# A graph layer's prologue rebuilt: logits from unnormed rows, one root for two scales, a split graph product, and coefficients gathered by DMA

**Trace summary.** One profiled execution on the slowest core, in us unless ns is written; L12 is line 12 of the kernel. 1 busy time (PEld: TensorE's weight loads), 2 busy tenths in 40 slices (PEclk: granted clock), 3 DMA queues, 4 the chain that ended last, 5 costly groups with the idle time before them and its releaser, 6 DMA issues.

```text
span 441.1 us, 7545 instructions
## 1 busy us (share of the span) xinstructions
PE 397.1 (90%) x2673; PEld 242.0 (55%) x2676; DVE 212.3 (48%) x546; ACT 120.5 (27%) x181; POOL 127.6 (29%) x227
## 2 busy tenths in 40 slices
PE   0979879999999999599599999797599999989997
PEld 0547735445447454344344554343388888858885
DVE  4977754943322233222221232217797654586663
ACT  1513623122121221111111221124234535403330
POOL 2000069910004535546455455001592000000000
PEclk9998669999998999989879999899789999999999
DMA  8999947999999999999999999999696744000001
GB/s 248 328 408 409 275 122 276 343 391 382 409 408 407 400 399 402 405 398 403 399 401 402 401 400 397 413 409 386 246 415 215 282 131 156 0 1 1 1 0 48
DMA packets 42208, 131.39 MB, mean 298 GB/s; under 512 B 9568, under 2 KB 9568, under 8 KB 41504
## 3 DMA queue, kind: packets, MB, share of 16 engines
q1 hardware_dynamic: 35696, 125.33, 74.6%
q0 software_dynamic: 5440, 4.34, 4.1%
q10 hardware_dynamic: 1040, 1.30, 1.3%
HBM read 126.08 MB, written 4.87 MB: 297 GB/s over the span
## 4 chain that ended last, share of the span: by engine, by line
PE 65%; SPq 13%; DVE 8%; DMA 8%; issue 3%; ACT 1%; DVEq 0%
PE ps L1184 15%; PE ps L1148 7%; PE ps L1147 7%; PE ps L1146 7%; PE ps L1198 6%; PE ps L1157 6%; SPq L309 5%; DMA ring<-in_L_ffn_w_dram 4%; DMA ring<-in_L_gnn_bases_dram 4%; PE ps L1208 3%; SPq L303 3%; SPq L301 2%; SPq L326 2%; PE ps L1063 2%; PE ps L1369 1%
## 5 line engine op out<-in xcount | busy, mean ns | idle before, releaser
L1184 PE MATMUL ps<-ring,pair_arena 128*64 128x512 f32 (+1 forms) x512 | 100.0, 660 | 13.2 <-DMA ring<-in_L_ffn_w_dram 12.6
L1184 PEld LDWEIGHTS ps<-ring,pair_arena 128*64 128x64 f32 (+1 forms) x512 | 28.2, 135 | 71.4 <-issue 70.1
L877 DVE SCALAR_TENSOR_TENSOR pair_arena<-ps,slot_weight,pair_arena 128x256 f32<-128x256 f32 x26 | 12.6, 483 | 105.1 <-ACT pair_arena L557 105.1
L471 POOL DMA_INDIRECT cell_table<-csum_now,idx_now x34 | 53.4, 1570 | 9.3 <-issue 9.1
L1157 PEld LDWEIGHTS ps<-pair_arena 128*128 128x128 bf16 x624 | 37.3, 117 | 20.5 <-issue 20.4
L1198 PE MATMUL ps<-ring,pair_arena 128*64 128x512 f32 (+1 forms) x256 | 47.9, 598 | 0.0
L557 ACT ACTIVATE pair_arena<-ps 128x256 f32<-128x256 f32 x26 | 10.0, 383 | 128.0 <-PE ps L1184 128.0
L1146 PE MATMUL ps<-split_units,split_arena 128*128 128x512 f32 x112 | 43.6, 389 | 0.0
L1147 PE MATMUL ps<-split_units,split_arena 128*128 128x512 f32 x112 | 43.6, 389 | 0.0
L1148 PE MATMUL ps<-split_units,split_arena 128*128 128x512 f32 x112 | 43.6, 389 | 0.0
L1157 PE MATMUL ps<-pair_arena 128*128 128x128 bf16 x624 | 41.3, 224 | 2.3 <-DVE pair_arena L807 2.3
(11 more groups left out here) (256 smaller groups left out, 518.9 us busy)
## 6 DMA issues: line engine op xcount, KB each, us to landing
ring<-in_L_ffn_w_dram SPq DMA_DIRECT2D x192, 512.0 KB, 13.5
ring<-in_L_gnn_bases_dram SPq DMA_DIRECT2D x16, 512.0 KB, 10.6
ring<-in_L_ffn_W_dram SPq DMA_DIRECT2D x16, 512.0 KB, 4.8
cell_table<-prologue_constants SPq DMA_DIRECT2D x16, 256.5 KB, 13.7
areg<-cell_table POOLq DMA_DIRECT2D x1, 2048.0 KB, 9.4
extra<-cell_table POOLq DMA_DIRECT2D x1, 2048.0 KB, 13.5
extra<-in_L_ffn_w_dram SPq DMA_DIRECT2D x3, 512.0 KB, 15.2
pair_arena<-in_L_gnn_weight_dram SPq DMA_DIRECT2D x1, 1024.0 KB, 6.6
```

Source lines behind the costliest of these rows:

```text
L471: gp.indirect_dma_start(out=tables[odd], out_offset=bass.IndirectOffsetOnAxis(ap=idx_now[:, odd:odd + 1], axis=0), in_=csum_now[:, odd], i ...
L1184: last = mm(ps[rows, 2, :], xg[:, k, rows], w13.rearrange("p (a k m) -> p a k m", a=2, k=K)[:, :, k, :], start=k == 0, stop=k == K - 1)
```

**Timings so far.**

| what | value |
|---|---|
| median of 3 runs | 440.58 us (438.42 to 442.84) |
| the profiled execution | 442.82 us, span 441.1 us |
| TensorE matmuls | 397.1 us, 90% of the span |
| VectorE / ScalarE / GpSimd | 212.3 / 120.5 / 127.6 us |
| memory traffic | 126.08 MB read, 4.87 MB written: 297 GB/s over the span |
| moved in 60 to 70 us / 70 to 80 us | 64 GB/s / 384 GB/s |

**Computes.**

```python
def ln(x): return (x - mean(x)) / sqrt(var(x) + 1e-5)          # over the 512 columns

# 1. graph convolution
adj = zeros(256, 256); adj[src, dst] = 1; adj[dst, src] = 1; adj = adj + eye
dinv = 1 / sqrt(adj.sum(1))
x = x + (dinv[:, None] * adj * dinv[None, :]) @ (ln(x) @ weight) + bias
# 2. mixture of experts: E = 64, groups of 8, 4 groups and 8 experts kept for each row
scores = sigmoid(ln(x) @ gate_w.T); idx = grouped_top8(scores + gate_b)
w = scores[idx] / sum(scores[idx]) * 2.5
x = x + sum_k w_k * (silu(ln(x) @ w1[k]) * (ln(x) @ w3[k])) @ w2[k]
# 3. relational graph layer: 32 relations in 8 bases
weight_r = sum_b w_comp[r, b] * bases[b]
x = x + segment_sum((ln(x) @ weight_r)[etype, src] * edge_weight, dst) + h_bias
# 4. each row by one of 8 matrices, chosen by the bin of its first normed column
x = x + ln(x) @ W[bin(ln(x)[:, 0])]
```

**Modification.** In the prologue, h becomes x minus its mean, and the norm's scale is folded into the scale of y0; the roots of the degree and of degree times variance are taken in one ScalarE call, with one Newton round behind it. ScalarE makes 16 of the 34 source one-hots, and both products with the first weight stand behind the counting. The graph product runs on y0 split into a high and a low part. The gate's logits are made from transposed x itself and from gate rows with their mean taken off; the norm enters as the scale of the sigmoid. The relation coefficients, which were a product of one-hots, are gathered by 34 indirect transfers on GpSimd, 11 early and 23 behind the first rest of h. Slot weights come behind the expert sort; ranks are kept one higher, against an iota from one; four of the nine groups of key rows move into the first units. The later norms use a root of ScalarE and one Newton round as well; the table additions move from GpSimd to VectorE, the split of matrix 0 behind the transposes, and the overflow experts' weights get a place of their own.

```diff
-            sp.dma_start(xcur[:, :, :], x.rearrange("(t p) d -> p t d", p=P)).then_inc(s_x, 16)
+            sp.dma_start(xcur[:, 0, :], x[0:P, :]).then_inc(s_x, 16)
+            sp.dma_start(xcur[:, 1, :], x[P:2 * P, :]).then_inc(s_x1, 16)
+            sp.wait_ge(s_edges, 32)
             sp.dma_start(w0_sb, w0.rearrange("(p k) o -> p k o", k=K)).then_inc(s_w0, 16)
...
-            sp.wait_ge(s_tabsum, B)
...
+            def gather_coefs(c):
+
+                gp.indirect_dma_start(out=coef[:, c, :], out_offset=None, in_=w_comp,
+                                      in_offset=bass.IndirectOffsetOnAxis(ap=rel_i[:, c:c + 1], axis=0)).then_inc(s_coefg, 16)
+
+            pool.wait_ge(s_rel, 16)
+            for c in range(EC // 3):
+                gather_coefs(c)
...
             pool.wait_ge(s_ohread, EC)
+            pool.wait_ge(s_h1, T)
+            pool.wait_ge(s_h1st, 1)
+            gp.tensor_tensor(h_r, h[:, :, :], hb[:, 0], ALU.subtract).then_inc(s_rest, 1)
+            for c in range(EC // 3, EC):
+                gather_coefs(c)
+
...
+            def src_onehots(i):
+
+                at = FROM + i * GROUP
+                for c in range(at, at + GROUP):
+                    last = sc.activation(S1[:, c, :], iota_n[:, :], ACT.Square, bias=nsrc[:, c:c + 1])
+                last.then_inc(s_sqs, 1)
+                act.wait_ge(s_sqs, i + 1)
+                sc.activation(S1[:, at:at + GROUP, :], S1[:, at:at + GROUP, :], ACT.Relu, bias=ones[:, 0:1],
+                              scale=-1.0).then_inc(s_src1, 1)
...
+            act.wait_ge(s_qv, 1)
+            sc.activation(q_root[:, :], q_v[:, :], ACT.Sqrt).then_inc(s_qroot, 1)
+            act.wait_ge(s_ysc, 1)
+            for t in range(T):
+                act.wait_ge(s_y0, t + 1)
+                sc.activation(y0[:, 0, t, :], ps[:, t, :], ACT.Copy, scale=yscale[:, t:t + 1]).then_inc(s_y0hi, 1)
...
+            def root_out(n):
+                act.wait_ge(s_var, n)
+                sc.activation(root[:, :], nw_v[:, :], ACT.Sqrt).then_inc(s_root, 1)
...
+            for t in range(T):
+                act.wait_ge(s_hT, t + 1)
+                sc.copy(hT[:, :, t * P:(t + 1) * P],
+                        ps[:, 2 + t, :].rearrange("p (k n) -> p k n", k=K)).then_inc(s_hTsb, 1)
+            root_out(1)
+            sc.activation(warm[:, :], ones[:, 0:1], ACT.Sigmoid)
+            act.wait_ge(s_rstd, 1)
+            for t in range(T):
+                act.wait_ge(s_logit, t + 1)
+                sc.activation(scores[:, t, :], ps[:, 4 + t, 0:E], ACT.Sigmoid,
+                              scale=rstd[:, t:t + 1]).then_inc(s_score, 1)
...
+            sc.activation(warm[:, :], ones[:, 0:1], ACT.Sqrt)
+            root_out(2)
             act.wait_ge(s_h2T, 1)
-            sc.copy(hT3[:, 0], ps[:, 6:8, :].rearrange("p a (k n) -> p (a k) n", k=2)).then_inc(s_h2Tsb, 1)
+            sc.copy(hT3[:, 0, 0:2], ps[:, 6, :].rearrange("p (k n) -> p k n", k=2)).then_inc(s_h2Thi, 1)
...
-            def rsqrt(out_, in_, add):
-
-                link(v_.tensor_scalar(nw_v[:, :], in_, add, None, ALU.add))
-                link(v_.tensor_scalar(nw_i[:, :], nw_v[:, :].bitcast(i32), 1, None, ALU.logical_shift_right))
-                link(v_.tensor_scalar(out_.bitcast(i32), nw_i[:, :], -1.0, float(0x5F3759DF), ALU.mult, ALU.add))
-                for _ in range(3):
-                    link(v_.scalar_tensor_tensor(out=nw_t[:, :], in0=out_, scalar=-0.5, in1=nw_v[:, :],
-                                                 op0=ALU.mult, op1=ALU.mult))
-                    link(v_.tensor_tensor(nw_t[:, :], nw_t[:, :], out_, ALU.mult))
-                    link(v_.scalar_tensor_tensor(out=out_, in0=nw_t[:, :], scalar=1.5, in1=out_,
-                                                 op0=ALU.add, op1=ALU.mult))
-
-            def norm_stats(begun=False):
+            def rsqrt_rooted(out_, in_, add, n):
+
+                v_.tensor_scalar(nw_v[:, :], in_, add, None, ALU.add).then_inc(s_var, 1)
+                dve.wait_ge(s_root, n)
+                link(v_.reciprocal(out_, root[:, :]))
+                link(v_.scalar_tensor_tensor(out=nw_t[:, :], in0=out_, scalar=-0.5, in1=nw_v[:, :],
+                                             op0=ALU.mult, op1=ALU.mult))
+                link(v_.tensor_tensor(nw_t[:, :], nw_t[:, :], out_, ALU.mult))
+                v_.scalar_tensor_tensor(out=out_, in0=nw_t[:, :], scalar=1.5, in1=out_,
+                                        op0=ALU.add, op1=ALU.mult).then_inc(s_rstd, 1)
+                dve.wait_ge(s_rstd, n)
...
+            for t in range(T):
+                link(v_.bn_aggr(mv[:, t, :], stats[:, t, :]))
+            for t in range(T):
+                v_.tensor_scalar(h[:, t, :], xcur[:, t, :], mv[:, t, 0:1], None, ALU.subtract).then_inc(s_h0, 1)
...
+            for c in range(EC):
+                if c < FROM:
+                    v_.tensor_scalar(S1[:, c, :], iota_n[:, :], srcf[:, c:c + 1], None, ALU.is_equal)
+                v_.tensor_scalar(D1[:, c, :], iota_n[:, :], dstf[:, c:c + 1], None, ALU.is_equal).then_inc(s_onehot, 1)
...
+            dve.wait_ge(s_ysc, 1)
+            for t in range(T):
+                dve.wait_ge(s_y0hi, t + 1)
+                v_.scalar_tensor_tensor(out=y0[:, 1, t, :], in0=ps[:, t, :], scalar=yscale[:, t:t + 1],
+                                        in1=y0[:, 0, t, :].bitcast(fp32), op0=ALU.mult, op1=ALU.subtract).then_inc(s_y0lo, 1)
...
-                link(v_.scalar_tensor_tensor(out=xcur[:, t, :], in0=ps[:, 6 + t, :], scalar=dinv[:, t:t + 1],
-                                             in1=xcur[:, t, :], op0=ALU.mult, op1=ALU.add))
-            norm_stats()
+                v_.scalar_tensor_tensor(out=xcur[:, t, :], in0=ps[:, 6 + t, :], scalar=dinv[:, t:t + 1],
+                                        in1=xcur[:, t, :], op0=ALU.mult, op1=ALU.add).then_inc(s_x2, 1)
+                dve.wait_ge(s_x2, t + 1)
+                link(v_.bn_stats(stats[:, t, :], xcur[:, t, :]))
+            norm_stats(1, begun=True)
...
+            dve.wait_ge(s_rest, 1)
+            dve.wait_ge(s_h1st, 2)
+            v_.tensor_tensor(hb[:, 2], h_r, hb[:, 1], ALU.subtract).then_inc(s_hb, 1)
...
+            def slot_weight_thirds():
+
+                link(v_.tensor_tensor(gw[:, :, :], scores[:, :, :], sel[:, :, :], ALU.mult))
...
-                dve.wait_ge(s_coef, 1)
+                dve.wait_ge(s_coefg, 16 * EC)
+                dve.wait_ge(s_ew, 16)
+                link(v_.tensor_tensor(coef[:, :, :], coef[:, :, :], ew_sb[:, :].unsqueeze(2).to_broadcast([P, EC, B]), ALU.mult))
...
+            slot_weight_thirds()
+            make_onehots(first_unit(1))
...
+            def add_tables(b):
+
+                v_.tensor_tensor(atab[:, :, :, b], atab[:, :, :, b], atab_odd[:, :, :, b], ALU.add).then_inc(s_tabsum, 1)
...
-            dve.wait_ge(s_h2Tsb, 1)
+            dve.wait_ge(s_h2T, 1)
+            v_.tensor_copy(hT3[:, 0, 2:4], ps[:, 7, :].rearrange("p (k n) -> p k n", k=2)).then_inc(s_h2Thi, 1)
+            matrix_lo(0)
+            dve.wait_ge(s_h2Thi, 2)
             v_.tensor_tensor(hT3[:, 1], ps[:, 6:8, :].rearrange("p a (k n) -> p (a k) n", k=2),
                              hT3[:, 0].bitcast(fp32), ALU.subtract).then_inc(s_h2Tsb, 1)
-            dve.wait_ge(s_b1, 16)
-            for t in range(T):
-                link(v_.tensor_tensor(xcur[:, t, :], xcur[:, t, :], bias1_sb[:, :], ALU.add))
-
+            matrix_lo(1)
+            dve.wait_ge(s_atab, 32)
+            add_tables(0)
+            add_tables(1)
...
+                if b + 2 < B:
+                    add_tables(b + 2)
...
+            def transpose_x():
+                for t in range(T):
+                    pe.wait_ge(s_x2, t + 1)
+                    for k in range(K):
+                        last = tr(ps[:, 2 + t, k * P:(k + 1) * P], xcur[:, t, k::K], ident[:, :])
+                    last.then_inc(s_hT, 1)
...
             for c in range(EC):
                 count(c)
+            pe.wait_ge(s_T0sb, 1)
+            pe.wait_ge(s_w0, 16)
             pe.wait_ge(s_lk, 1)
             for t in range(T):
                 for st in range(T):
                     last = tr(ps[:, 6, t * N + st * P:t * N + (st + 1) * P], links[:, st, t * P:(t + 1) * P], ident[:, :])
             last.then_inc(s_lkT, 1)
+            xw_product(0)
             xw_product(1)
...
             pe.wait_ge(s_adj, 1)
             for t in range(T):
                 for st in range(T):
-                    pe.wait_ge(s_y0d, st + 1)
-                    last = mm(ps[:, 6 + t, :], adj[:, st, t * P:(t + 1) * P], y0[:, st, :],
-                              start=st == 0, stop=st == T - 1)
+                    if t == 0:
+                        pe.wait_ge(s_y0hi, st + 1)
+                    mm(ps[:, 6 + t, :], adj[:, st, t * P:(t + 1) * P], y0[:, 0, st, :], start=st == 0, stop=False,
+                       skip_group_check=True)
+            for t in range(T):
```

(114 more changed lines are left out.)

192 lines of the change are left out of this document (85 added, 107 removed).

**Forecast.** The prediction took the prologue up to the sorted order and the passage from expert to relational layer to set the end. It summed 440.6 - 9.5 + 5 - 6 = 429.9, predicting 429 us, range 421 to 437.

**After the run.** Run time went down by 3.1%.

The changed kernel took 427.06 us as the median of 4 runs (426.59 to 427.87), beside 440.83 us for the kernel before (438.42 to 442.84): a ratio of 0.9692, with a 95% interval of 0.964 to 0.9743, or 13.8 us less. Its profiled execution took 427.1 us, with a span of 425.3 us against 441.1. The profiled execution of the kernel before was 2.0 us longer than its median, so what the two traces show apart, 15.8 us, is a little more than the 13.8 us between the medians.

What follows compares the result with a forecast made beforehand.

Steps and rivals of the forecast that it cites:

- The order comes 9.5 us sooner: Prologue, after the selection: the expert order and first expert product were to gain about 9.5 us.
- The counting: Prologue: with no root ahead of the subtraction and shared one-hots, counting was to finish about 3.7 us sooner.
- the second product with the first weight: Prologue: x·W0, now behind the counting, takes 3.6 us back, so the second product ends near 31 us as before.
- The term for the scores: Prologue: logits start some 8 us sooner, and scores come at about 39.6 instead of 49.1 us.
- An earlier order carries through: Expert stream: DMA engines are nearly always busy (9 tenths) between prologue and passage, so an earlier order should carry through.
- The gathers cost 3 us of stall and 2 us of packets: GpSimd's coefficient gathers: 23 end near 79 us, VectorE asks near 75; about 3 us stall plus 2 us small packets.
- The passage gains 5 us, the third norm 1 us: From expert layer to relational layer: 5 us gained with the split copies, and 1 us at the third norm.
- The queue behind the matrix split (0.7 us): Passage: the last rows no longer queue behind a matrix split, 0.7 us gained.
- the two Newton rounds (1.1 us): Passage: two Newton rounds go, 1.1 us gained.
- The normed rows h: Passage: h, at 2.82 us beside GpSimd's table additions, falls to about 1.0 us.
- the additions fit into VectorE's gaps: Passage: the table additions moved from GpSimd were to fit VectorE's gaps; no size given.
- The terms of the sum: Whole kernel: 440.6 - 9.5 + 5 - 6 = 429.9 us, so about 429.

**Why the prediction came out right, and which of its steps failed.**

The forecast was 429 us with a range of 421 to 437, and the kernel took 427.06 us. The gain has two main causes. The DMA engines no longer wait for the expert order, so the last down product of the experts starts 8.1 us sooner; and the passage from the experts to layer 3 takes 6.8 us less, mostly because GpSimd's table additions no longer hold up VectorE there. The runs do not settle which is the larger: with the wait of the DMA engines filled in both kernels, their medians are still 9.7 us apart where they were 13.8.

**The order comes 9.5 us sooner: right way, size too small.** The order copy came 11.1 us sooner (65.89 to 54.77 us). The counting ended 5.8 us sooner, not 3.7, and so the second product with the first weight ended near 28.7 us and not 31. The term for the scores was mis-sized most: they were there at 36.7 us, 12.3 us sooner than before, and 39.6 was forecast. The logits took 1.95 us and not 3.68, as the granted clock had been 0.50 there before, the level of 1.2 GHz, and was 1.00 after, 2.4 GHz. Some of it was lost again behind the scores: an addition of 0.19 us on VectorE took 1.43 us while GpSimd's subtraction ran. The first expert product stayed as slow as before, 6.16 us against 6.36, at a granted clock of 0.61 in 48 to 55 us, behind a stretch in which TensorE had idled 2.4 us ahead of the rank products. With 102 small matmuls put in ahead of the transposes it took 3.65 us at a clock of 1.00.

**An earlier order carries through: this step failed.** Here it held only as long as the DMA engines had a hole to close. Before the change they idled 8.0 us between the end of the zeroing and the first listed weights (share 0.25 in 60 to 64 us, 0.00 in 64 to 68); after it they never idle there, and the last down product started 8.1 us sooner. The rest of the 11.1 us went into the zeroing, which still held the engines at about 200 GB/s until about 62 us when the order was out at 54.77. Shown from both sides: six zeroing transfers more (an estimated 6.5 us of DMA work, as the sixteen take some 18 us) cost the changed kernel 7.5 us (ratio 0.9862 against 0.9692), and the kernel before only 2.6 us (1.0059), its last down product not moving at all (301.26 against 301.38 us). With these transfers the two kernels' orders were 11.5 us apart and their last down products 1.7 us, and the medians 9.7 us. And in the changed kernel with 102 small matmuls put in, the order was out at 53.70 us with logits from unnormed rows and at 59.54 us with logits from normed ones, and the last down product started at 295.43 and 295.56 us. The times of these two, 427.66 and 429.5 us, and that of the kernel with logits from normed rows and no such matmuls, 430.47 us, overlap in their intervals, so what an order some 5 us later costs in the changed kernel's time is not settled.

**The gathers cost 3 us of stall and 2 us of packets: wrong.** A gather took 0.97 us, not the 1.57 us of a scatter, which also adds at its target; the last was issued at 67.8 us, and VectorE used the coefficients at 76.42 us without waiting. Without the 23 late gathers the kernel took 427.18 us, the same. It is luck that these 5 us stood where 3.0 us were truly lost, for the other reason above. Without them the sum would have come out near 425 us, and the two errors that are left, 1.6 us too little gained and 2.0 us too much given back, point the same way.

The Trainium skill, in "DMA: Bandwidth & Descriptors", section "Specifications", puts the smallest transfer for full rate at 512 bytes or more; the gathers' 32 bytes a row are far under it, and here they raised the busy share (1.15 with them in 48 to 52 us, 1.06 without) and not the time.

**The passage gains 5 us, the third norm 1 us: right in size, a little low, but wrong on what the additions held up.** From the last down product to the first links product the time fell by 6.8 us (30.7 to 23.9), and behind it by 0.9 us. The queue behind the matrix split (0.7 us) and the two Newton rounds (1.1 us) came as forecast. The normed rows h fell from 2.82 to 1.00 us, also as forecast, but not because the additions had moved: with the additions alone back on GpSimd h took 1.00 us too, since it is now done before the tables arrive. That kernel took 435.97 us (ratio 0.9879, 8.2 us more), and its passage 29.2 us, 5.3 us more, so the additions do carry most of the gain; what they held up were VectorE's splits. Two matrix splits took 4.15 and the next two 4.85 us beside them and 2.35 us without, and TensorE waited 1.9 and 2.0 us for these. In the kernel before, where h was slow, TensorE's granted clock fell to 0.50 behind it, and the first base product took 6.60 us and not 4.28. The Trainium skill, in "SBUF — State Buffer", section "Who interferes with whom", says that a VectorE operation and one of GpSimd can exclude each other from the port pair that they share, the loser waiting for the whole instruction. By that rule, operations with two inputs in this memory are hit, and the trace agrees: the splits have two, and two of them grew by 1.8 and by 2.5 us. That the additions fit into VectorE's gaps was right: two took 2.48 us, and TensorE waited 0.26 us at the first links product.

The terms of the sum add up to 430.1 us and not to 429.9, a gain of 10.5 us; the forecast of 429 is a rounding down from there. The spans of the two profiles are 8.1 + 6.8 + 0.9 = 15.8 us apart, the medians 13.8 us, so every large term of the gain had been put too low.

**What to carry to other kernels.**

Before pricing a shorter prologue ahead of a stream that keeps the DMA engines full, look whether they idle while it runs: what it can gain in the stream is that hole, 8.0 us here, and work queued ahead of the stream, such as the zeroing of tables at half the usual rate, counts as much as the instructions do. Work taken off GpSimd can pay though GpSimd is not the engine that is waited for, if VectorE works beside it: 5.3 us in the passage here. And a few matmuls more can be free: 102 small ones, 2.70 us, left the time as it was, and in the trace the higher clock granted later gave theirs back.

**What the runs showed of the hardware.**

The zeroing transfers, 2 KB a row from the core's memory to tables in device memory, ran at about 200 GB/s with the engines fully busy, half of the 400 GB/s of the weight loads. An addition of two tables, 128x512, took GpSimd 2.7 to 3.1 us beside VectorE's splits, and the same addition took VectorE 1.1 to 1.3 us. An indirect gather of 128 rows of 32 bytes held GpSimd for 0.94 to 1.33 us, an indirect scatter with addition for 1.57 us. The same form of 102 matmuls of 8 columns took 6.06 us in the kernel before, with weights read at a step of 34 elements, and 2.70 us with weights side by side. The granted clock was 1.00 in 34 to 40 us of the kernel before, so it does not explain the difference; the step was not tested by itself.

The Trainium skill, in "TensorE: Matmul & The Clock Gate", section "What's actually happening", has two levels of this clock and lets idle time bring the lower one. The trace of the changed kernel agrees: the idle 2.4 us ahead of the rank products stood before a clock of 0.50 in 44 to 48 us. The kernel with the 102 extra matmuls, without that gap, had 1.00 there; but its clock had fallen to 0.52 in 36 to 40 us, though TensorE was busy for 3.71 of the 4 us before. Idle time does not account for that fall, and what brought it stays open.
